# The second layer's shared expert, moved from attention B's router to the combining stage

**Profiler page.** How to read it: one execution, slowest core, us unless ns; L and a number is a source line. 1 busy time by engine, 2 the same in 40 slices (tenths; PEclk the granted TensorE clock), 3 DMA queues, 4 the chain that set the end, 5 groups by cost and what they waited for, 6 DMA issues and landing times. The chain is left out here.

```text
span 1316.4 us, 23840 instructions
## 1 busy us (share of the span) xinstructions
PE 1065.1 (81%) x6796; PEld 791.6 (60%) x6796; DVE 842.2 (64%) x2524; ACT 672.2 (51%) x1891; POOL 580.3 (44%) x717
## 2 busy tenths in 40 slices
PE   4588999999639999867999999999999459999200
PEld 2344555554218999734767777777777349999100
DVE  4565788876437666447687887877765358666333
ACT  2155677776414444336677767777677224444000
POOL 3123467667660000145556767677457320000576
PEclk8688999999959999879999999999999769999655
DMA  3366765551527555311001111110000235555344
GB/s 111 86 204 198 236 188 156 147 165 38 172 89 248 175 169 173 117 51 33 13 21 33 38 41 37 37 45 33 13 22 33 96 100 161 177 172 166 100 124 124
DMA packets 117838, 142.85 MB, mean 109 GB/s; under 512 B 12896, under 2 KB 106736, under 8 KB 116560
## 3 DMA queue, kind: packets, MB, share of 16 engines
q1 hardware_dynamic: 78192, 77.99, 19.8%
q0 software_dynamic: 13376, 37.50, 9.1%
q10 hardware_dynamic: 26144, 25.86, 6.1%
HBM read 76.02 MB, written 65.14 MB: 107 GB/s over the span
## 5 line engine op out<-in xcount | busy, mean ns | idle before, releaser
L1625 PE MATMUL f_experts_ps_g<-f_experts_rows_t,f_experts_stage 128*128 128x128 f32 x1536 | 206.3, 278 | 0.3 <-issue 0.2
L1625 PEld LDWEIGHTS f_experts_ps_g<-f_experts_rows_t,f_experts_stage 128*128 128x128 f32 x1536 | 189.7, 194 | 1.1 <-issue 0.7
L1204 POOL TENSOR_SCALAR g_w<-g_w,b_share 128x256 f32<-128x256 f32 x128 | 133.2, 1041 | 115.3 <-DVE b_share L1478 113.3
L1344 ACT ACTIVATE g_w<-b_ps_s,b_peak 128x256 f32<-128x256 f32 x256 | 119.1, 471 | 108.6 <-DVE b_peak L1485 107.5
L947 DVE TENSOR_REDUCE a_row_max<-a_ps_m 128x2 bf16<-128x512 f32 (+1 forms) x192 | 129.6, 683 | 51.3 <-PE a_ps_m L719 50.3
L848 ACT ACTIVATE a_probs<-a_ps_s 128x512 f32<-128x512 f32 x192 | 113.7, 603 | 80.8 <-PE a_ps_s L687 80.4
L1197 POOL DMA_INDIRECT b_got<-results,g_slot_out x64 | 69.5, 1086 | 170.4 <-POOLq L136 157.6
L1740 POOL DMA_INDIRECT store_got<-results,g_slot_out x64 | 63.9, 999 | 179.9 <-PEq L1758 160.7
L1243 PE MATMUL b_ps_s<-b_k_t,b_weights_q_t 128*128 128x256 f32 x512 | 133.6, 383 | 0.0
L654 POOL TENSOR_SCALAR_AFFINE_SELECT a_probs<-a_probs 128x512 f32<-128x512 f32 x128 | 85.6, 676 | 106.3 <-ACT a_probs L848 105.7
L1651 ACT COPY f_experts_rows_t<-f_experts_ps_t 128x256 f32<-128x256 f32 x192 | 71.4, 372 | 105.1 <-PE f_experts_ps_t L1616 104.8
(11 more groups left out here) (298 smaller groups left out, 2343.4 us busy)
## 6 DMA issues: line engine op xcount, KB each, us to landing
f_experts_rows<-slots_in SPq DMA_DIRECT2D x192, 128.0 KB, 2.2
results<-f_experts_res SPq DMA_DIRECT2D x192, 128.0 KB, 1.9
slots_in<-a_zeros ACTq DMA_DIRECT2D x16, 1024.0 KB, 5.5
g_w<-a_scratch SPq DMA_DIRECT2D x48, 192.0 KB
g_w<-in_w ACTq DMA_DIRECT2D x4, 2048.0 KB, 9.4
g_w<-in_w SPq DMA_DIRECT2D x6, 1024.0 KB, 8.9
a_scratch<-a_parts_t SPq DMA_DIRECT2D x8, 512.0 KB, 3.3
a_k_t<-a_scratch SPq DMA_DIRECT2D x72, 32.0 KB
```

The costliest lines, as they stand in the source:

```text
L1204: nc.gpsimd.tensor_scalar(probs[:, n % PROBS, 0], probs[:, n % PROBS, 0], share[:, n % SMALL, 0:1], None, ALU.mult).then_inc(p_scaled, 1)
L1344: last = nc.scalar.activation(probs[:, n % PROBS, c], ps_s[:, n % 2, c * T:(c + 1) * T], ACT.Exp, bias=peak[:, n % SMALL, c:c + 1], accum_ ...
L1625: last = nc.tensor.matmul(ps_g[:, j % 2, half * P:(half + 1) * P], stage[:, j % STAGES, k, half * INNER:(half + 1) * INNER], rows_t[:, j % ...
```

**Timings so far.**

| What | us |
| --- | --- |
| median of 3 runs (lowest to highest) | 1322.74 (1318.77 to 1324.37) |
| the profiled execution, its own time | 1318.07 |
| its span | 1316.4 |
| PE busy in the span | 1065.1 (81%) |
| DVE busy | 842.2 (64%) |
| ACT busy | 672.2 (51%) |
| POOL busy | 580.3 (44%) |

**Reference program.**

```python
x = x + attn_a(layernorm(x)); x = x + ffn(layernorm(x))     # first layer
x = x + attn_b(layernorm(x)); x = x + ffn(layernorm(x))     # second layer

def ffn(h_in):                     # 32 experts, 4 chosen for each token, inner width 128
    h = rmsnorm(h_in, norm_w)
    logits = h @ gate_w.T          # 32 columns: the router
    routed = top-4 experts of each token, weighted by a softmax
    shared = silu(h @ shared_gate_w) * (h @ shared_up_w) @ shared_down_w
    return h_in + routed + shared
```

**Patch.** In attention B a subclass of the router, `DeferringRouter`, computes logits only (`G`, one piece for both tiles, 32 columns). SyncE stores the turned rows of every batch to a DRAM tensor, 256 KB each, and loads the second half of `w2` after the last of these stores has been issued. The place of attention B's weights is freed at its end. During `f2` GpSimd loads the turned rows (2 MB). In the last stage TensorE, ScalarE and VectorE compute the shared expert of each batch beside GpSimd's gathers, and VectorE adds it to x after the routed results. The first layer is as it was.

```diff
+class DeferringRouter(Router):
+    WORK = ("Rt", "G", "P")
...
+    def store_turned(self, sp, b, read):
+        read(sp, ("Rt", b))
+        sp.dma_start(self.g.xin_t[b], self.xin_t[:].rearrange("p k c t -> p (k c t)")).then_inc(self.turned_stored, 16)
...
+    def tensor_work(self, pe, name, b, bank, read, free):
...
+        elif name == "G":
+            read(pe, ("Rt", b))
+            free(pe, (name, b))
+            for c in range(2):
+                for k in range(KD):
+                    last = nc.tensor.matmul(bank[:, c * E:(c + 1) * E], self.xin_t[:, k, c], g.w_gates[:, k, LOGIT_AT:LOGIT_AT + E],
+                                            start=(k == 0), stop=(k == KD - 1))
+        else:
+            pe.wait_ge(self.chose_ready, b + 1)
+            free(pe, (name, b))
+            nc.tensor.matmul(bank[:, 0:2 * E], g.const("before"), self.chose[:].rearrange("p c e -> p (c e)"), start=True, stop=False)
+            last = nc.tensor.matmul(bank[:, 0:2 * E], g.ones[:], self.before[:, b % 2].rearrange("p c e -> p (c e)"), start=False, stop=True)
+        last.then_inc(self.ready[name], 1)
...
+    def scalar_work(self, act, name, b, bank, left):
...
+            wait(act, self.turned_stored, 16 * b)
+            nc.scalar.copy(self.xin_t[:].rearrange("p k c t -> p (k c t)"), bank).then_inc(left, 1)
...
+            nc.scalar.copy(self.logits[:].rearrange("p c e -> p (c e)"), bank[:, 0:2 * E]).then_inc(left, 1)
...
+class SharedExpert:
...
+    def load(self, eng):
+        for b in range(B):
+            eng.dma_start(self.xin_t[:, b].rearrange("p k t -> p (k t)"), self.g.xin_t[b]).then_inc(self.loaded, 16)
...
+    def open(self, pe, b):
+        wait(pe, self.act_ready, b - 1)
+        for half, at in enumerate((GATE_AT, UP_AT)):
+            for k in range(KD):
+                last = self.nc.tensor.matmul(self.ps_g[:, b % 2, half * 2 * P:(half + 1) * 2 * P], self.g.w_gates[:, k, at:at + INNER],
+                                             self.xin_t[:, b, k], start=(k == 0), stop=(k == KD - 1))
+        last.then_inc(self.opened, 1)
+
+    def down(self, pe, b):
+        pe.wait_ge(self.act_ready, b + 1)
+        wait(pe, self.added, b - 1)
+        for c in range(2):
+            last = self.nc.tensor.matmul(self.ps_y[:, b % 2, c * D:(c + 1) * D], self.act[:, b % 2, c * P:(c + 1) * P], self.g.w_down[:], start=True, stop=True)
+        last.then_inc(self.down_ready, 1)
+
+    def gate(self, act, b):
+        act.wait_ge(self.opened, b + 1)
+        wait(act, self.act_ready, b - 1)
+        self.nc.scalar.activation(self.silu[:, b % 2], self.ps_g[:, b % 2, 0:2 * P], ACT.Silu).then_inc(self.silu_ready, 1)
+
+    def multiply(self, dve, b):
+        dve.wait_ge(self.silu_ready, b + 1)
+        wait(dve, self.down_ready, b - 1)
+        self.nc.vector.tensor_tensor(self.act[:, b % 2], self.silu[:, b % 2], self.ps_g[:, b % 2, 2 * P:4 * P], ALU.mult).then_inc(self.act_ready, 1)
+
+    def add(self, dve, b):
+        dve.wait_ge(self.down_ready, b + 1)
+        tiles = self.g.x[:, b * 2:b * 2 + 2, :]
+        self.nc.vector.tensor_tensor(tiles, tiles, self.ps_y[:, b % 2].rearrange("p (c d) -> p c d", c=2), ALU.add).then_inc(self.added, 1)
...
-    SLOTS_OF = {0: ("G1", "T"), 1: (None, "M0"), 2: (None, None), 3: ("P", "M1"), 4: ("R0", "M2"), 5: ("R1", "M3"), 6: ("R2", "D"), 7: ("R3", "M4"),
-                8: (None, "M5"), 9: ("R4", "M6"), 10: ("R5", "M7"), 11: ("R6", "X"), 12: ("R7", "L0"), 13: ("L1", None), 14: ("Rt", None), 15: ("G0", None)}
-    BEHIND = {"X": -2, "L0": -2, "L1": -2, "Rt": 1, "G0": 1, "G1": 2, "P": 2, "D": 2}
+    SLOTS_OF = {0: (None, "T"), 1: (None, "M0"), 2: (None, None), 3: ("P", "M1"), 4: ("R0", "M2"), 5: ("R1", "M3"), 6: ("R2", None), 7: ("R3", "M4"),
+                8: (None, "M5"), 9: ("R4", "M6"), 10: ("R5", "M7"), 11: ("R6", "X"), 12: ("R7", "L0"), 13: ("L1", None), 14: ("Rt", None), 15: ("G", None)}
+    BEHIND = {"X": -2, "L0": -2, "L1": -2, "Rt": 1, "G": 1, "P": 2}
...
         def _(sp):
+            for b in range(B):
+                router.store_turned(sp, b, read)
             sp.wait_ge(weighed, B * GROUPS)
             for e in range(E // 2, E, 8):
                 sp.dma_start(g.w2[:, e:e + 8], dram["w2"][e:e + 8].rearrange("e i h -> i e h")).then_inc(w2_loaded, 16)
             sp.wait_ge(w2_loaded, 16 * 2)
+            router.all_stored(sp)
...
-                    if v == 7 and 0 <= t - 2 < B:
-                        router.add_shared(dve, t - 2, ps_w[:, bank_of["D", t - 2]], left[bank_of["D", t - 2]])
...
-                            router.open_gate(dve)
...
-                            router.pass_up(dve)
...
         def _(dve):
-            for i in range(TILES):
-                combine.add(dve, i, g.weight[:, i])
+            for b in range(B):
+                shared.multiply(dve, b)
+                combine.add(dve, b * 2, g.weight[:, b * 2])
+                combine.add(dve, b * 2 + 1, g.weight[:, b * 2 + 1])
+                dve.wait_ge(combine.added, (b + 1) * 2 * TOPK)
+                shared.add(dve, b)
+
+        @block.tensor
+        def _(pe):
+            for b in range(B + 1):
+                if b < B:
+                    shared.open(pe, b)
+                if b:
+                    shared.down(pe, b - 1)
...
-        w = BWeights(nc, ctx)
-        ffn_experts(nc, g, "f1", lambda eng: w.load(eng, dram), w.wait_loaded)
-        zero_semaphores(nc)
-        attention_b(nc, g, w, dram)
-        ffn_experts(nc, g, "f2", None, None)
-        combine_and_store(nc, g, out)
+        with ExitStack() as held:
+            w = BWeights(nc, held)
+            ffn_experts(nc, g, "f1", lambda eng: w.load(eng, dram), w.wait_loaded)
+            zero_semaphores(nc)
+            attention_b(nc, g, w, dram)
+        shared = SharedExpert(nc, g, ctx)
+        ffn_experts(nc, g, "f2", shared.load, shared.wait_loaded)
+        combine_and_store(nc, g, shared, out)
```

More of the change, by code:

```diff
@@ L259, in __init__ @@
         self.nc, self.g, self.ready = nc, g, ready
+        self.own_buffers(m)
         self.stats, self.mv = m.sb("r_stats", [P, 2, 6]), m.sb("r_mv", [P, 2, 2])
@@ L264, in __init__ @@
         self.xin, self.xin_t = m.sb("r_xin", [P, 2, 2, D]), m.sb("r_xin_t", [P, KD, 2, P])
-        self.gates, self.act, self.act_t = m.sb("r_gates", [P, 2, GATES]), m.sb("r_act", [P, 2, INNER]), m.sb("r_act_t", [P, 2, P])
         self.top8, self.idx8 = m.sb("r_top8", [P, 2, 8]), m.sb("r_idx8", [P, 2, 8], U32)
@@ L276, in __init__, with own_buffers @@
         self.sent = [m.sem(f"r_sent{s}") for s in range(2)]
+    def own_buffers(self, m):
+        self.gates, self.act, self.act_t = m.sb("r_gates", [P, 2, GATES]), m.sb("r_act", [P, 2, INNER]), m.sb("r_act_t", [P, 2, P])
+        self.logits = self.gates[:, :, LOGIT_AT:LOGIT_AT + E]
     def vector(self, dve):
@@ L334, in choose @@
     def choose(self, dve, b, c):
-        v, logits = self.nc.vector, self.gates[:, c, LOGIT_AT:LOGIT_AT + E]
+        v, logits = self.nc.vector, self.logits[:, c]
         wait(dve, self.first_ready, b)
@@ L454, in finish, with own_buffers, all_stored, squares @@
         self.nc.vector.tensor_copy(self.g.totals[:], self.before[:, B % 2, 0]).then_inc(route.totalled, 1)
+class DeferringRouter(Router):
+    WORK = ("Rt", "G", "P")
+    def own_buffers(self, m):
+        self.logits, self.squared = m.sb("r_logits", [P, 2, E]), m.sb("r_squared", [P, 2, D])
+        self.turned_stored = m.sem("r_turned_stored")
+    def store_turned(self, sp, b, read):
+        read(sp, ("Rt", b))
+        sp.dma_start(self.g.xin_t[b], self.xin_t[:].rearrange("p k c t -> p (k c t)")).then_inc(self.turned_stored, 16)
+    def all_stored(self, sp):
+        sp.wait_ge(self.turned_stored, 16 * B)
+    def squares(self, act, b, c):
+        act.wait_ge(self.h_ready, b * 2 + c + 1)
+        wait(act, self.rrms_ready, b)
+        self.nc.scalar.activation(self.squared[:, c], self.xin[:, b % 2, c], ACT.Square, scale=D ** -0.5,
+                                  accum_out=self.ssq[:, c:c + 1]).then_inc(self.ssq_ready, 1)
+    def tensor_work(self, pe, name, b, bank, read, free):
+        nc, g, ident = self.nc, self.g, self.g.const("ident")
+        if name == "Rt":
+            pe.wait_ge(self.xin_ready, b * 2 + 2)
+            free(pe, (name, b))
+            for c in range(2):
+                for k in range(KD):
+                    last = nc.tensor.transpose(bank[:, (k * 2 + c) * P:(k * 2 + c + 1) * P], self.xin[:, b % 2, c, k * P:(k + 1) * P], ident)
+        elif name == "G":
[7 more added lines that the diff above has]
+            pe.wait_ge(self.chose_ready, b + 1)
+            free(pe, (name, b))
+            nc.tensor.matmul(bank[:, 0:2 * E], g.const("before"), self.chose[:].rearrange("p c e -> p (c e)"), start=True, stop=False)
+            last = nc.tensor.matmul(bank[:, 0:2 * E], g.ones[:], self.before[:, b % 2].rearrange("p c e -> p (c e)"), start=False, stop=True)
+        last.then_inc(self.ready[name], 1)
```

(57 more changed lines are left out.)

**Predicted.** TensorE was taken to bound attention B where the change acts. From 1322.7 us, minus 12 (heads' loop), minus 4 (end of attention B), plus 2 (experts' and last stages) gave 1309 us, range 1300 to 1318.

**Outcome.** Change in run time: -0.74%.

| What | before | after |
| --- | --- | --- |
| median of 8 runs, us (lowest to highest) | 1319.64 (1314.58 to 1324.37) | 1309.34 (1305.21 to 1315.94) |
| ratio after to before, 95% interval | | 0.9926 (0.9899 to 0.9954) |
| the profiled execution, its own time, us | 1318.07 | 1309.29 |
| its span, us | 1316.4 | 1307.6 |

The kernel is 10.3 us faster by the medians, 0.5 to 1.0% by the interval; the two profiled spans differ by 8.8 us. Five more runs of the kernel before lowered its median from 1322.74 to 1319.64 us. In 26 further runs, taken beside the experiments, its median was 1317.62 us, which would make the gain 8.3 us.

A forecast was written before the change was run, and what follows sets the result against it.

The forecast's parts named there:

- the queue paces this stage: Attention B, 800 to 840 us: bound by TensorE, busy 38.92 of 40 us at the full granted clock.
- the other engines' relief brings little there: Attention B: the VectorE and ScalarE work that leaves should bring little beyond the TensorE gain.
- The heads' loop: Attention B while heads still run: about 2 us less TensorE work a batch, six batches, 12 us gained.
- the logits: Router's gate products in attention B: eight logits-only records estimated at 0.9 to 1.4 us, a gain of about 0.8 us.
- work taken from the queue comes off the time almost in full: Attention B: work removed from TensorE's queue should shorten the time almost one for one, 2 us a batch.
- The end of attention B: Last two batches, lower clock: narrower products, shorter copy and earlier position counting save perhaps 4 us.
- The experts' stage: Second expert stage: must load 2 MB beside its rows; with eight blocks loaded ahead, put at 1 us slower.
- strongest way to slower: 2 MB load starves second expert stage's row loads, about 13 us; without attention B gain, 1336 us; slower 0.06.
- The last stage: Last stage: gathers set the pace, VectorE is half idle, so only the last addition is exposed, about 1 us.
- The late reload of `w2`: Second half of w2 loads after the last store of turned rows, before the scatters are through; no size given.

**Why the prediction was right, and where its sum was not.**

The cause of the gain is TensorE's queue in attention B. Between the first and the last score product the kernel took 416.8 us before and 408.9 us after, and TensorE was busy for some 95% of it, nearly all at the full granted clock. With unused products put back on TensorE alone the stretch took 419.4 us and the kernel 1317.3 us, as good as before (ratio to the kernel before 0.9986, interval 0.9967 to 1.0004). With the old amount of VectorE and ScalarE work put back alone the stretch took 408.7 us; three like batches in its middle took 160.9 us, against 160.0 in the changed kernel and 164.1 before. The forecast that the queue paces this stage for the most part, and that the other engines' relief brings little there (about a fifth of the gain), was right.

The forecast of 1309 us was met (1309.34), but in part by luck: it was reckoned from 1322.7 us, and more runs put the kernel before at 1319.6, from where the same sum would have given 1305.6. The sum expected a gain of 14 us; the medians show 10.3 and the traces 8.8. Term by term:

- **The heads' loop (the stretch between first and last score product), forecast 12 us from 2 us of TensorE work a batch in six batches, measured 7.9.** TensorE's work was sized well: in three like batches it fell by 2.1 us a batch, and the logits took 0.81 us a batch against an estimate of 0.9 to 1.4. The step that failed was that work taken from the queue comes off the time almost in full: of the 2.1 us a batch 1.4 did. Over the whole loop 3.5 us came back as waiting, and 1.6 us went to a stretch of 3.4 us at a granted clock of 0.50, which the kernel before did not have. In the three batches one wait is new, 0.7 us a batch:

```profile
PE b_ps_w L1430 <- ACT b_k_t L1498: 2.0, 3, 0.7
```

  It is the wait for ScalarE's copy of the turned keys before a batch's first query product, in the whole loop 5.3 us, six times, against 2.6 us, twice, before. The trace shows a pace that the change did not touch at the turn of a batch. VectorE's maxima of three successive heads on the timeline (start, length), the kernel before and then the changed one:

```profile
704.71 0.69 DVE L1485 TENSOR_REDUCE b_peak<-b_ps_s 128x2 f32<-128x512 f32 x1 [1.59 <-PE b_ps_s L1243]
...
708.61 0.68 DVE L1485 TENSOR_REDUCE b_peak<-b_ps_s 128x2 f32<-128x512 f32 x1
...
711.47 0.68 DVE L1485 TENSOR_REDUCE b_peak<-b_ps_s 128x2 f32<-128x512 f32 x1
```

```profile
704.18 0.69 DVE L1607 TENSOR_REDUCE b_peak<-b_ps_s 128x2 f32<-128x512 f32 x1 [1.59 <-PE b_ps_s L1365]
...
708.07 0.68 DVE L1607 TENSOR_REDUCE b_peak<-b_ps_s 128x2 f32<-128x512 f32 x1
...
710.93 0.68 DVE L1607 TENSOR_REDUCE b_peak<-b_ps_s 128x2 f32<-128x512 f32 x1
```

  Both have 3.9 and 2.9 us from start to start; the longer gap is filled by VectorE's work on the next batch's latents, and the two wide gate products, which TensorE no longer has to do, used to lie mostly in it, so their relief gained nothing there. Moving the query product a slot later did not help: the loop took 413.8 us. That VectorE's row of small operations sets this gap is read from the trace and was not tried alone.
- **The end of attention B, where the last batches' router runs as a chain up to the scatters, forecast 4 us, measured 5.1.** The last batch's gate products, 4.04 us long, became logits of 1.92 us, and the transposes and the copies around them are gone. With VectorE and ScalarE work put back 2.1 of the 5.1 us came back; with TensorE products put back beside the chain none did (42.0 us). Here an operation counts by standing in the chain, on whichever engine. How the other 3 us divide was not tried.
- **The experts' stage, forecast 1 us slower, measured 4.0.** This was the mis-sized term: the forecast put the load of 2 MB of turned rows at 1 us, since eight row blocks are loaded ahead. They were no cushion, since the 2 MB arrive just while these first blocks are fetched: in the stage's first 10 us the DMA engines were 91% busy, and TensorE did half as many matmuls as before in the same time (24 records against 48), at a granted clock of 0.50 instead of 0.69 of full speed, that is at 1.2 GHz throughout. With one batch loaded instead of eight the stage fell from 158.4 to 156.0 us, against 154.4 before; other kernels with all eight loads took 157.3 to 158.7 us. So the load is shown for 1.3 to 2.7 us. Of the rest it is known that the first row block was turned 1 us later even with one load (2.9 us behind its issue instead of 1.9) and that the clock rose later (8.6 us into the stage instead of 6.2); the cause of both stays open. The forecast's strongest way to slower, 13 us for row loads starved by the 2 MB, named this mechanism at several times its size. The Trainium skill (DMA: Bandwidth & Descriptors, Issuing engines are not separate DMA queues) says that transfers started by different engines end up on the same 16 DMA engines and interleave; the trace agrees, since with GpSimd's eight loads beside them the third of SyncE's row blocks was turned 7.3 us behind the first row load, and 6.0 us with one.
- **The last stage, forecast 1 us slower, measured 0.7.** Only the last addition (0.69 us) is exposed; the gathers keep their pace of 1.3 us.
- **The late reload of `w2` cost nothing seen.** It is issued at 1035.9 us, behind the last store of turned rows, and the experts' first row load still follows the last scatter by 3.8 us, as before.

**What to carry to other kernels.**

Work moved out of a stage pays only as far as it sits in that stage's fullest queue; find the queue's share of the stage, then look for the spots where it already waits, since there the next chain takes over and keeps part of the gain (here 0.7 of 2.1 us a batch). Data that is fetched for a later stage should not be fetched while a stage fills its pipeline: the same 2 MB have over 140 us to arrive in, and they were all asked for in the first five (a later load was not tried). In the serial end of a stage every operation in the chain counts, so shortening the chain there brings time even where the engine is mostly idle; TensorE products put beside the chain cost nothing here.

**What the runs showed of the hardware.**

- Products of 32 columns with 128x128 float32 weights are not cheap in proportion: eight records advance TensorE by 0.81 us, 0.10 us each, at the full granted clock, beside 0.24 us for a record of 288 columns (four advance it by 0.97 us, from 704.51 to 705.48 in the kernel before). The weight loads show a mean of 0.19 us each in both kernels. A product nine times narrower saved little over half.

```profile
704.51 1.13 PE L412 MATMUL b_ps_w<-g_w_gates,b_r_xin_t 128*128 128x288 f32 x4
705.48 0.60 PE L1267 MATMUL b_ps_t<-g_consts,g_w 128*128 128x128 f32 x4
```

- The stretch ahead of attention B, which no edit touched, took between 599.7 and 604.8 us to the first score product in six profiled executions. A spread of 5 us is as large as the effects told apart here; the length of the edited stage shows them, where totals alone would not.
- The granted clock can also fall inside a stage that TensorE fills for 95%: in three of the six executions it was 0.50 for 3.4 us near the end of the heads' loop (997.2 to 1000.6 us in the changed kernel), in a fourth at 770 us, in two not at all. The fall in the changed kernel cost 1.6 us, more than some of the effects looked for.
